# A vision tower on one core: routed expert weights loaded over 128 partitions, and token turning moved behind the second products

**Profile.** How to read it: one execution, slowest core, us unless ns; L and a number is a source line. 1 busy time by engine, 2 the same in 40 slices (tenths; PEclk the granted TensorE clock), 3 DMA queues, 4 the chain that set the end, 5 groups by cost and what they waited for, 6 DMA issues and landing times.

```text
span 744.8 us, 10864 instructions
## 1 busy us (share of the span) xinstructions
PE 531.2 (71%) x3752; PEld 340.8 (46%) x3771; DVE 325.8 (44%) x1119; ACT 219.2 (29%) x776; POOL 124.6 (17%) x157
## 2 busy tenths in 40 slices
PE   1969897657628747787777968989799354675664
PEld 1646553435516532455445536969544111243332
DVE  5289789999981451221112145756453000000001
ACT  1355456675733201332332312525140000000000
POOL 0051744586740050000000220000000000000000
PEclk9977886756757958998899979999788787888889
DMA  8300000001000059999997139100000999999995
GB/s 195 113 1 1 0 1 0 2 0 35 0 0 2 4 162 303 314 291 274 282 293 251 36 102 416 43 1 0 0 1 26 427 423 425 417 408 412 412 412 212
DMA packets 39924, 124.65 MB, mean 167 GB/s; under 512 B 5724, under 2 KB 18552, under 8 KB 35784
## 3 DMA queue, kind: packets, MB, share of 16 engines
q1 hardware_dynamic: 38984, 122.54, 45.8%
q0 software_dynamic: 896, 1.58, 0.7%
HBM read 119.77 MB, written 4.33 MB: 167 GB/s over the span
## 4 chain that ended last, share of the span: by engine, by line
PE 38%; DMA 22%; DVE 20%; SPq 8%; issue 6%; ACT 5%; POOL 2%; DVEq 0%; ACTq 0%; POOLq 0%
PE bank L611 34%; DMA arena<-in_fc 15%; DMA OT<-expert_rows 4%; DVE arena L1476 3%; SPq L480 3%; DVE arena L1504 2%; SPq L525 2%; ACT arena L1145 2%; DVE arena L1508 2%; PE bank L980 2%; POOL expert_rows L598 1%; SPq L482 1%; DMA arena<-in_w2e 1%; DVE arena L1556 1%; SPq L476 1%
## 5 line engine op out<-in xcount | busy, mean ns | idle before, releaser
L611 PE MATMUL bank<-arena,OT 128*64 128x192 f32 (+2 forms) x640 | 84.7, 435 | 0.9 <-DVE OT L1698 0.5
L611 PE MATMUL bank<-arena,v 128*32 128x384 f32 x384 | 44.4, 630 | 34.8 <-DMA arena<-in_fc 34.8
L611 PE MATMUL bank<-cstb 128*128 128x512 bf16 (+1 forms) x228 | 61.6, 425 | 5.2 <-issue 3.0
L1284 ACT ACTIVATE OT<-bank,v 128x64 f32<-128x64 f32 x192 | 41.0, 345 | 82.0 <-PE bank L877 82.0
L611 PE MATMUL bank<-arena,L 128*32 128x192 f32 x768 | 43.4, 387 | 27.8 <-DMA arena<-in_fc 26.7
L611 PEld LDWEIGHTS bank<-arena,OT 128*64 128x64 f32 (+1 forms) x640 | 50.0, 152 | 22.5 <-issue 20.1
L611 PE MATMUL bank<-arena,qf 64*128 64x257 f32 (+1 forms) x144 | 40.1, 558 | 17.8 <-ACT qf L1099 9.6
L611 PEld LDWEIGHTS bank<-arena,L 128*32 128x32 f32 x768 | 27.2, 128 | 43.5 <-DMA arena<-in_fc 32.3
L611 PE MATMUL bank<-PT,v 128*64 128x128 f32 (+1 forms) x192 | 23.3, 385 | 29.3 <-ACT PT L1099 29.3
L611 PEld LDWEIGHTS bank<-arena,v 128*32 128x32 f32 x384 | 14.5, 138 | 64.5 <-DMA arena<-in_fc 39.0
L611 PEld LDWEIGHTS bank<-cstb 128*128 128x128 bf16 (+1 forms) x247 | 25.3, 108 | 38.8 <-issue 16.9
(11 more groups left out here) (335 smaller groups left out, 963.8 us busy)
## 6 DMA issues: line engine op xcount, KB each, us to landing
arena<-in_fc SPq DMA_DIRECT2D x32, 1152.0 KB, 12.0
arena<-in_fc SPq DMA_DIRECT2D x64, 576.0 KB, 12.0
arena<-in_w2e SPq DMA_DIRECT2D x31, 576.0 KB, 5.2
arena<-in_w1e SPq DMA_DIRECT2D x31, 384.0 KB, 4.5
arena<-in_w1e SPq DMA_DIRECT2D x62, 96.0 KB, 4.6
expert_rows<-hb SPq DMA_DIRECT2D x1, 1536.0 KB, 10.7
OT<-expert_rows SPq DMA_DIRECT2D x16, 96.0 KB, 5.8
expert_out<-neg SPq DMA_DIRECT2D x16, 96.0 KB, 3.5
```

The lines of the kernel that those rows point to most:

```text
L611: return nc.tensor.matmul(o, l, r, start=start, stop=stop, **kw)
L1284: nc.scalar.activation(hT[p % 2][:, m, r], bank[:, 2 + 2 * (p % 2) + m // 3, at:at + R], ACT.Gelu, bias=b1t[:, m, 2 * p + g:2 * p + g + 1] ...
```

**Starting point.**

| what | value |
|---|---|
| median of 3 runs | 744.33 us (742.4 to 748.85) |
| the profiled execution's own time | 746.62 us |
| its span | 744.8 us |
| TensorE busy | 531.2 us (71%) |
| VectorE / ScalarE / GpSimd busy | 325.8 / 219.2 / 124.6 us |
| hardware DMA queue | 38984 packets, 122.54 MB |
| DMA rate in the slices of the last stage, whole matrices | 408 to 427 GB/s |
| DMA rate in full slices of the routed stage | 251 to 314 GB/s |
| from issue to landing, median: tokens / results stored | 5.8 / 3.5 us |
| GpSimd idle ahead of the first scatter at 266.85 us | 54.43 us, ended by VectorE's positions |
| VectorE idle ahead of L1604, at about 26 us | 4.9 us, ended by the clearing of `expert_rows` |

**Task.**

```python
logits = jnp.einsum('bld,ed->ble', x, Wr)              # 16 experts
probs = jax.nn.softmax(logits, axis=-1)
top_p, top_idx = jax.lax.top_k(probs, 2)
gating = jnp.sum(jax.nn.one_hot(top_idx, 16) * top_p[..., None], axis=-2)
gate_e = jnp.moveaxis(gating, -1, 0)
def step(y, params):
    W1e, b1e, W2e, b2e, ge = params                    # W1e 192 x 768, W2e 768 x 192
    h = gelu(jnp.einsum('bld,df->blf', x, W1e) + b1e)
    out = jnp.einsum('blf,fd->bld', h, W2e) + b2e
    return (y + ge[..., None] * out, None)
y, _ = jax.lax.scan(step, y0, (W1, b1, W2, b2, gate_e))
return x + y
```

**Modification.** The last 64 feature rows of an expert's first matrix are now loaded by one transfer: each row of 768 is cut into two half rows of 384, and half row 2i + a lies on partition 2i + a, so 128 partitions are filled. To match it, GpSimd copies the normalised tokens into rows of 256 in which each of the last 64 features stands twice in succession; the scattered rows in DRAM, their clearing and the token loads grow from 192 to 256 columns. After the turn on TensorE, VectorE writes the last 128 rows twice, once masked to even partitions and once to odd ones (`parity`). The products over the last features are then four with all 128 rows (half of them zeros), where they were four with 64 rows on separate quarters of the array. The tokens of p + 2 are now turned after the second products of p, and VectorE's order is changed in the same way.

```diff
@@ -96,7 +96,7 @@
 
 def vit_tower(nc, a):
     out = a["out"]
-    xs = nc.dram_tensor("expert_rows", (MT * R, D), F32).ap()
+    xs = nc.dram_tensor("expert_rows", (MT * R, 2 * P), F32).ap()
     ys = nc.dram_tensor("expert_out", (MT * R, D), F32).ap()
     with ExitStack() as ctx:
         def sb(name, shape, dt=F32):
@@ -222,8 +222,10 @@
         yt = [flat(neg)[:, n * D:(n + 1) * D] for n in range(NB)]
         hr = flat(neg)[:, NB * D:NB * D + FF].rearrange("p (m n) -> p m n", m=MF)
         hT = [flat(OT0)[:, n * MF * P:(n + 1) * MF * P].rearrange("p (m n) -> p m n", m=MF) for n in range(2)]
-        xg = [flat(OT0)[:, 2 * MF * P + n * D:2 * MF * P + (n + 1) * D] for n in range(NB)]
-        xgT = flat(OT0)[:, 2 * MF * P + NB * D:2 * MF * P + NB * D + 2 * P].rearrange("p (k n) -> p k n", k=2)
+        xg = [flat(OT0)[:, 2 * MF * P + n * 2 * P:2 * MF * P + (n + 1) * 2 * P] for n in range(NB)]
+        xnd = flat(L)[:, 0:TILES * 2 * P].rearrange("p (t n) -> p t n", t=TILES)
+        xgT = flat(OT0)[:, 2 * MF * P + NB * 2 * P:2 * MF * P + NB * 2 * P + 3 * P].rearrange("p (k n) -> p k n", k=3)
+        parity = sb("parity", [P, 2])
         b1s = flat(v0)[0:E, 0:FF]
         b1n = flat(v0)[0:E, FF:2 * FF]
         past = flat(v0)[0:E, 2 * FF:2 * FF + MT * E].rearrange("p (t e) -> p t e", t=MT)
@@ -446,7 +448,7 @@
                 sp.dma_start(mix[r, r], a["cst"][0:H, lo:lo + H]).then_inc(s_wo0, 16)
                 sp.dma_start(eyeh[r, :], a["cst"][0:H, at:at + H]).then_inc(s_wo0, 16)
             sp.dma_start(xs.rearrange("(t p) d -> p t d", p=P),
-                         hb[:, 0, :].unsqueeze(1).to_broadcast([P, MP, D])).then_inc(s_xz, 16)
+                         hb[:, 0:2, :].rearrange("p a d -> p (a d)")[:, 0:2 * P].unsqueeze(1).to_broadcast([P, MP, 2 * P])).then_inc(s_xz, 16)
             def failures(t):
                 sp.wait_ge(s_bad, t + 1)
                 sp.dma_start(bads, nbad).then_inc(s_row, 16)
@@ -476,9 +478,7 @@
                 e = sp.value_load(eid[0:1, j:j + 1], min_val=0, max_val=E - 1)
                 of = lambda x: x[ds(e, 1)].rearrange("e p f -> (e p) f")
                 sp.dma_start(w1a[n], of(w1d[:, 0:P, :])).then_inc(s_ew[n // 2], 16)
-                for half in range(2):
-                    sp.dma_start(w1b[n][R * half:R * half + R, :],
-                                 of(w1d[:, P:D, half * (FF // 2):(half + 1) * (FF // 2)])).then_inc(s_ew[n // 2], 16)
+                sp.dma_start(w1b[n], w1d[ds(e, 1), P:D, :].rearrange("e p (a f) -> (e p a) f", a=2)).then_inc(s_ew[n // 2], 16)
                 sp.dma_start(tile_at[n][:, 3 * FF // 2:SLOT], of(w2d)).then_inc(s_ew[n // 2], 16)
 
             def pair_weights(p):
@@ -534,7 +534,7 @@
         @block.gpsimd
         def _(pool):
             nc.gpsimd.memset(h[:, TILES - 1, :], 0.0).then_inc(s_cleared, 1)
-            nc.gpsimd.memset(hb[:, 0, :], 0.0).then_inc(s_cleared, 1)
+            nc.gpsimd.memset(hb[:, 0:2, :], 0.0).then_inc(s_cleared, 1)
             nc.gpsimd.memset(am[:, :], 0.0).then_inc(s_cleared, 1)
             nc.gpsimd.memset(ones2, 1.0).then_inc(s_cleared, 1)
             nc.gpsimd.memset(mix, 0.0).then_inc(s_cleared, 1)
@@ -591,12 +591,16 @@
                 normalise(t - 1)
             logits(3)
 
-            pool.wait_ge(s_xz, 16)
+            pool.wait_ge(s_xn, 2 * TILES)
+            nc.gpsimd.tensor_copy(xnd[:, :, 0:P], xn[:, :, 0:P]).then_inc(s_xz, 1)
+            nc.gpsimd.tensor_copy(xnd[:, :, P:2 * P].rearrange("p t (n a) -> p t n a", a=2),
+                                  xn[:, :, P:D].unsqueeze(3).to_broadcast([P, TILES, R, 2])).then_inc(s_xz, 1)
+            pool.wait_ge(s_xz, 18)
             pool.wait_ge(s_pos, 1)
             for t in range(TILES):
                 for k in range(TOPK):
                     nc.gpsimd.indirect_dma_start(xs, bass.IndirectOffsetOnAxis(posi[0:rows(t), k, t:t + 1], 0),
-                                                 xn[0:rows(t), t, :], None).then_inc(s_scat, 16)
+                                                 xnd[0:rows(t), t, :], None).then_inc(s_scat, 16)
             for n in range(NB):
                 pool.wait_ge(s_yst[n], 16 * len(range(n, MP, NB)))
             for t in range(TILES):
@@ -847,12 +851,11 @@
 
             def turn_tokens(p):
                 last_odd = MT // 2 - 1
-                pe.wait_ge(s_ew[p % NB], 144 * (p // NB) + (80 if p == last_odd else 144))
+                pe.wait_ge(s_ew[p % NB], 112 * (p // NB) + (64 if p == last_odd else 112))
                 if p:
                     pe.wait_ge(s_gx, p)
                 nc.tensor.transpose(bank[:, 6, 0:P], xg[p % NB][:, 0:P], ident)
-                nc.tensor.transpose(bank[0:R, 6, P:2 * P], xg[p % NB][:, P:D], ident)
-                mm(bank[R:P, 6, P:2 * P], xg[p % NB][:, P:D], ident).then_inc(s_gxps, 1)
+                nc.tensor.transpose(bank[:, 6, P:2 * P], xg[p % NB][:, P:2 * P], ident).then_inc(s_gxps, 1)
 
             def fc1(p):
                 n = 2 * (p % NB)
@@ -864,11 +867,10 @@
                         r = slice(R * g, R * g + R)
                         mm(bank[r, half, 0:FF // 2], xgT[:, 0, r], w1a[n + g][:, half * (FF // 2):(half + 1) * (FF // 2)],
                            True, False)
-                for g in range(2):
-                    r = slice(R * g, R * g + R)
-                    for half in range(2):
-                        q = slice(R * half, R * half + R)
-                        i = mm(bank[r, half, 0:FF // 2], xgT[q, 1, r], w1b[n + g][q, :], False, True)
+                for half in range(2):
+                    for g in range(2):
+                        r = slice(R * g, R * g + R)
+                        i = mm(bank[r, half, 0:FF // 2], xgT[:, 1 + half, r], w1b[n + g], False, True)
                 i.then_inc(s_h1ps, 1)
 
             def turn_hidden(p):
@@ -896,9 +898,9 @@
                 turn_hidden(p)
                 if p + 1 < MP:
                     fc1(p + 1)
+                fc2(p)
                 if p + 2 < MP:
                     turn_tokens(p + 2)
-                fc2(p)
 
             stay_busy(60, 2)
             transpose_tiles(2)
@@ -1597,6 +1599,7 @@
             ts(bigd, identb, OWN / UNIT, None, ALU.mult).then_inc(s_wqs, 1)
             nc.vector.tensor_copy(belowb[:, :], const("below"))
             nc.vector.tensor_copy(onesb[:, :], const("ones"))
+            nc.vector.tensor_reduce(parity[:, :], ident.rearrange("p (n a) -> p a n", a=2), AX.X, ALU.add)
             link(tt(square[:, :], ident[0:E, 0:E], const("iota", E), ALU.mult))
             nc.vector.tensor_reduce(which[:, :], square[:, :], AX.X, ALU.add)
             dve.wait_ge(s_xz, 16)
@@ -1695,7 +1698,10 @@
 
             def turn_tokens(p):
                 dve.wait_ge(s_gxps, p + 1)
-                nc.vector.tensor_copy(xgT, bank[:, 6, 0:2 * P].rearrange("p (k n) -> p k n", k=2)).then_inc(s_gx, 1)
+                nc.vector.tensor_copy(xgT[:, 0, :], bank[:, 6, 0:P])
+                for half in range(2):
+                    i = ts(xgT[:, 1 + half, :], bank[:, 6, P:2 * P], parity[:, half:half + 1], None, ALU.mult)
+                i.then_inc(s_gx, 1)
 
             def hidden_rows(p):
                 dve.wait_ge(s_h1ps, p + 1)
@@ -1714,9 +1720,9 @@
             for p in range(MP):
                 if p + 1 < MP:
                     hidden_rows(p + 1)
+                expert_out(p)
                 if p + 2 < MP:
                     turn_tokens(p + 2)
-                expert_out(p)
 
             dve.wait_ge(s_scat, 16 * TOPK * TILES)
             for t in range(TILES):
```

**After the run.** The kernel now needs 3.2% less time.

The changed kernel takes 720.93 us (median of 4 runs, 718.24 to 722.38), the kernel before 743.37 us in the runs beside it (median of 4). The ratio is 0.9682, with a 95% interval of 0.9623 to 0.9741. The kernel before was timed anew beside each group of runs: 743.37 us here, 748.77 us (median of 19) beside the first three experiments and 751.34 us (median of 7) beside the last two. Runs of different groups are therefore compared by their ratio to it.

A forecast was written before the change was run, and what follows sets the result against it. The routed stage was taken as bound by a loop through the ring: 23 us saved over 12 pairs, less about 3 us for longer products and 2 us for clearing and landing, gives 744.3 - 18 = 726 us, range 716 to 739.

The forecast's parts named there:

- a loop through the ring: Routed stage, about 288 to 420 us: paced by a store-to-store chain, not one engine; 18.6 us over two pairs.
- The order as the main gain: Routed stage: second products and store no longer wait behind a later pair's landing; the loop spans three pairs instead of two.
- the strongest way to the other side: Transfers stay at some 282 GB/s, pairs keep 9.1 us, added costs exceed savings: 750 us; slower given 0.03.
- 282 GB/s, at a share of 0.94: Old transfers in the routed stage: about 2.6 MB a pair needs 9 us at this rate, 6.4 at the last stage's.
- The pace of 9.3 us before and 7.4 us after: Routed stage: time a pair for the 12 pairs paced by the ring, before and after the change.
- 23 us saved from twelve pairs: Routed stage: 12 x (9.3 - 7.4) = 23 us saved on the pairs paced by the ring.
- The loop of three pairs: Routed stage: 18.6 us plus about 3 us, less about 0.65 us for each of two tiles: roughly 20 us, 6.8 a pair.
- part of the way: Routed stage transfers: whole-partition loads raise the rate from 282 GB/s partly towards the last stage's, where a pair needs 6.4 us.
- the limits that stand close together: Routed stage, a pair: SyncE about 5.8 us, TensorE 6.5 us, transfers 6.4 us at the last stage's rate or 9 us.
- The longer products: TensorE's last features lose four-way overlap: about 0.6 us a pair, 5.8 becoming 6.5 with masked-copy waits; last four pairs about 3.
- The clearing: Ahead of the routed stage: the larger clearing and slower landing cost 2 us.
- one issue of 0.65 us a tile: SyncE in the routed loop: one issue fewer for each of two tiles, about 0.65 us each (0.48 us and its gap).

The follow-up runs named there:

- the first three experiments: Order alone on the kernel before: 0.9934; changed kernel with old order: 0.9795; changed kernel with last features in two transfers, partitions 0 to 63 and 64 to 127: 0.995.
- the last two: Changed kernel with the last features' transfer cut in two: by columns over all 128 partitions, 724.34 us; onto even and odd partitions, 735.86 us.

**Why the prediction was right, and where its steps were not.**

The prediction was 726 us (716 to 739), by a loop through the ring that the new order would lengthen from two pairs to three. The changed kernel took 720.93 us, against 743.37 us before. The range and the direction held; the weights of the causes did not, and part of the agreement is luck, because errors on both sides cancelled.

**The main cause.** The kernel before loaded a sixth of each expert's matrices (192 of 1152 KB) in two transfers over 64 neighbouring partitions each. Those made the DMA engines slow: with only the single transfer over 128 partitions undone in the changed kernel (two such transfers again, everything else as changed) the engines were full at 311 GB/s and the kernel took 744.14 us, 0.995 of the kernel before. With one transfer over 128 partitions they moved 400 GB/s. For the 2.59 MB of a pair (two experts, tokens in, results out) that is 8.3 us against 6.5 us. Neither the number nor the size of the transfers is behind it: two transfers of the same 96 KB, but each over all partitions, kept 391 GB/s and 724.34 us. The same 64 rows spread over even and odd partitions cost the engines 2.8 us a MB instead of 3.3. That kernel still took 735.86 us, 11.5 us more than the 724.34 us timed beside it, because SyncE needs longer to issue transfers of 64 rows, 7.3 us a pair, and was never seen waiting for a result from 315 to 392 us. So the wide transfer takes away two limits: the engines' 8.3 us, which ended last, and SyncE's 7.3 us close behind it.

The page "SBUF — State Buffer" of the Trainium skill, in "Door 1: The DMA port swizzle (why `[64,N]` ≈ `[32,N]`)", says that partitions 0 to 63 reach only half of SBUF's 16 DMA ports, 64 to 127 the other half, and that four neighbouring partitions share one. By that rule the even partitions reach all 16, and the traces agree in kind (2.8 us against 3.3 us a MB). The page gives about 218 GB/s as the limit for partitions 0 to 63 and 436 GB/s for all 128; the estimate from these figures for the 192 KB in question is 0.9 us instead of 0.45 us, a loss of 0.45 us a tile. Here the loss was about twice that, (8.3 - 6.5) / 2 = 0.9 us a tile, and the measurement decides. Which part of the engines' work is held up was not shown by any run.

**The order as the main gain: wrong in weight.** The prediction let the store come free from behind a later pair's landing, and took that as what lifts the loop, with the transfers' rate as a secondary limit. With the order alone the kernel took 742.87 us beside 748.77 us (ratio 0.9934). The loop did get longer by a pair, but in the median the landing of the tokens grew from 5.8 to 8.5 us, since the engines were already near full (share 0.92, then 1.04 at 319 GB/s). The prediction named exactly this as the strongest way to the other side and priced it at 750 us; the mechanism was real, but in the full change the wider transfers raised the rate. They did not make the landing short: its median is 7.7 us in the changed kernel. The prediction also took 282 GB/s, at a share of 0.94, for what the old transfers could do, where full engines gave 319.

**The order on top of the transfers: a smaller gain, less surely measured.** With the transfers alone the kernel took 733.93 us (ratio 0.9795), with the DMA share at 0.97 and 344 GB/s: the loop of two pairs left TensorE and the engines waiting in turn. In the traces the last result came 6.4 us earlier by the order, 10.5 us by the transfers and 28.3 us by both, but the traced run with the transfers alone was a slow one of its group, by 4.8 us. In the timed runs both together gave 0.9682, 1.1% better than the transfers alone; the two intervals (0.9623 to 0.9741 and 0.9719 to 0.9871) overlap slightly.

**The pace of 9.3 us before and 7.4 us after: both too slow.** The prediction took 23 us saved from twelve pairs at 9.3 and 7.4 us. The 9.3 us was read from one turn of the loop, and held only for that one and the one ahead of it. Over twelve pairs from the first result the kernel before took 8.65 us each and the changed kernel 6.43 us, which saves 26.7 us. Both errors go the same way, and in the difference they partly cancel; that the saving came near the forecast is in part luck.

The loop of three pairs was added up to about 20 us, or 6.8 us a pair. It measured 19.8 us, again by parts that cancel: the tokens took 8.0 us to land instead of 6.8 us, and from their landing to the next store it took 6.6 us, where 5.3 us and about 3 us more had been taken. The rise from 6.8 to 7.4 us a pair had no source. The rate was expected to come "part of the way" to that of the last stage, and came nearly all the way (400 of 408 to 427 GB/s).

Of the limits that stand close together, the transfers end last in the steady pairs. The engines are full there (share 1.04), and at 400 GB/s the 2.59 MB of a pair take 6.5 us; the pairs took 6.44 us each from 335.69 to 361.46 us. TensorE's own work is shorter: in the first pairs, with nearly everything landed, a pair took 6.02 us, where 6.5 us had been predicted, and in the steady pairs TensorE waited five times for tokens to land, 2.7 us in 35 us.

**The longer products: right, somewhat over-sized.** The four-way overlap of the 64-row products was lost. The prediction took 0.6 us a pair; measured were 46.5 - 39.6 = 6.9 us in 16 pairs, 0.43 us each. In the new order and with full engines, where the granted clock was 0.92 and 0.91, the old products took 31.1 + 15.2 = 46.3 us (the order alone) and the new ones 55.1 us (two transfers over neighbouring partitions), 0.55 us a pair. For the last pairs about 3 us had been taken; they cost 1.5 us. The short wait for the masked copies was there too, 4.3 us in all. TensorE had room for both: its granted clock was 1.00 (2.4 GHz) through the steady pairs, where it was 0.85 on average before, with waits for tokens of up to 4.6 us, and the second products took 34.3 us instead of 46.3 us for the same work. The order alone had brought these to 35.1 us: they no longer stand right behind the wait for the tokens. The first products do instead, and rose from 39.6 to 46.3 us there.

**The clearing: 2 us expected, nothing seen in this trace.** The first result came 3.1 us earlier than before, 1.0 us of it already at the first scatter; over all traces the start of the first scatter varies by 3 us, so a cost of this size could hide there. The clearing landed 1.1 us later, VectorE waited 1.0 us more for it, and 1.7 us less for ScalarE right behind it. GpSimd's copies took 2.1 us and were done 11 us before the positions, as predicted.

**Issues.** The prediction removed one issue of 0.65 us a tile, 1.3 us of the 6.5 us from a store to the issue of the next tokens. It missed that the transfer behind gets cheaper too, from 529 to 377 ns: in the undisturbed turn from 342.51 to 347.19 us that part takes 4.7 us. Where the issues stayed dear (64 rows on even and on odd partitions) SyncE needed 7.3 us a pair, and the kernel took 735.86 us although the engines were fast.

**What to carry to other kernels.**

Divide the DMA share by the rate and compare stages: a stage whose engines are busy at 3.3 us a MB, where others need 2.6, has transfers of a bad shape, and reordering alone may help it little, as it did here (0.7%). A transfer over a block of 64 partitions was such a shape here, and cost more to issue as well; fill all 128, even at the price of zeros in a product, if TensorE has room. And when a wait for a landing is taken off a chain, ask first whether the engines have the time to land more: here they had it only with the faster transfers. Last, a pace read from one turn of a loop is not the pace of all: here 9.3 us in one turn was 8.65 us over twelve pairs.

**What the runs showed that was not expected.**

- Two transfers of 96 KB over 64 neighbouring partitions cost about 0.9 us a tile more than one of 192 KB over 128 (311 against 400 GB/s in the steady pairs), while two over all partitions with runs of 768 B cost almost nothing (391 GB/s).
- SyncE issues a transfer of 64 rows in 480 to 486 ns and one of 128 rows in 333 to 342 ns. The same 128-row transfer of the second matrix takes 529 ns to issue behind a 64-row one, and 375 to 377 ns behind a 128-row one. Why was not looked into.
